# Grouped attention stage: the weighing passes of a key head spread 5, 5, 6, 5 over four steps, and the output copied at another place of ScalarE's order

## What was changed

The weighing passes are numbered 0 to 20 and dealt out by a table, 5, 5, 6 and 5 to the four steps, where before whole chunks of three passes were dealt out, 6, 6, 6 and 3. The order of the passes, their operands and their start and stop marks stay as they were. `copy_out` of a unit, which stood ahead of `highs` in step 0 of the unit after next, now stands in step 3 of the next unit, behind `highs` and ahead of the exponential; its wait for the last pass of the weighing stays.

```diff
+WEIGHED = (0, 5, 10, 16, 21)
...
-                for k in range(2 * i, min(2 * i + 2, PER)):
-                    last = matmul_parts(nc, ps[6], [value_parts[:, q % 2, s, k, :] for s in range(2)],
-                                        [probsT[:, q % 2, s, k, :, :].rearrange("p j t -> p (j t)") for s in range(2)],
-                                        k == 0, k == PER - 1)
+                for at in range(WEIGHED[i], WEIGHED[i + 1]):
+                    k, (sv, sp) = at // 3, ((0, 0), (0, 1), (1, 0))[at % 3]
+                    last = nc.tensor.matmul(ps[6], short(value_parts[:, q % 2, sv, k, :]),
+                                            short(probsT[:, q % 2, sp, k, :, :].rearrange("p j t -> p (j t)")),
+                                            start=at == 0, stop=at == 3 * PER - 1)
                 if i == QUAD - 1:
                     last.then_inc(c.sem("out_ready"), 1)
...
             for n in range(LAST + 1):
                 q, i = n // QUAD, n % QUAD
-                if q >= 2 and i == 0:
-                    copy_out(q - 2)
                 highs(n)
+                if q >= 1 and i == QUAD - 1:
+                    copy_out(q - 1)
                 if n + 2 <= LAST:
                     exp_scores(n + 2)
                 if i == 0:
                     split_values(q)
-            copy_out(QUADS - 2)
             copy_out(QUADS - 1)
```

## What the kernel has to compute

```python
def _L2_xattn_ref(hidden_states, encoder_hidden_states, attention_mask, Wq, bq, Wk, bk, Wv, bv, Wo, qn_w, kn_w):
    # NH = 16, NKV = 4, HD = 128, GROUPS = NH // NKV
    ...
    k = jnp.repeat(k, GROUPS, axis=1)
    v = jnp.repeat(v, GROUPS, axis=1)
    q = _rmsnorm(q, qn_w)
    k = _rmsnorm(k, kn_w)
    scale = 1.0 / np.sqrt(HD).astype(np.float32)
    scores = jnp.einsum('bhsd,bhed->bhse', q, k) * scale
    scores = scores + attention_mask[:, None, :, :]
    probs = jax.nn.softmax(scores.astype(jnp.float32), axis=-1).astype(q.dtype)
    out = jnp.einsum('bhse,bhed->bhsd', probs, v)
    out = out.transpose(0, 2, 1, 3).reshape(b, s, NH * HD)
    return out @ Wo
```

## The kernel as it stood

| what | value |
|---|---|
| time, median of 3 runs | 3140.8 us (3140.39 to 3143.44) |
| the profiled execution: own time, span | 3140.02 us, 3138.7 us |
| granted TensorE clock in the window 1640 to 2370 us (the stage without its ends) | 1.00 |
| busy in that window of 730 us | PE 726.88, DVE 603.32, ACT 536.78, POOL 112.43 |
| first matmul of the transposes of a step 0, and of the step 0 after it | 1986.71 and 2000.45 us, so a unit takes 13.74 us |
| one weighing pass in the chain that ended last | 0.23 us |
| first transpose to first weighing pass, step 0 and step 1 | 0.88 us (1986.71 to 1987.59) and 0.68 us (1990.29 to 1990.97) |
| copy of the outputs, ScalarE L1742, in step 0 | 1986.86 to 1987.44 us |

### Profiler output for the unedited kernel

How to read it: one execution, slowest core, us unless ns; L and a number is a source line. 1 busy time by engine, 2 the same in 40 slices (tenths; PEclk the granted TensorE clock), 3 DMA queues, 4 the chain that set the end, 5 groups by cost and what they waited for, 6 DMA issues and landing times.

```text
span 3138.7 us, 58311 instructions
## 1 busy us (share of the span) xinstructions
PE 3061.0 (98%) x20535; PEld 2470.6 (79%) x20535; DVE 2150.9 (69%) x3536; ACT 1749.0 (56%) x3133; POOL 936.5 (30%) x378
## 2 busy tenths in 40 slices
PE   8999999999999999999989999999998999999998
PEld 6888888887588888888668888888885588888754
DVE  5677677674388888888668888888884365555252
ACT  4445454453344444444257777777773199999422
POOL 4788787781033333333211111111110000000000
PEclk9999999999999999999999999999999999999999
DMA  7555555555666666666564444444432677777653
GB/s 278 180 203 186 186 206 182 188 180 183 226 200 187 187 197 188 196 185 178 164 195 118 105 108 112 111 102 111 118 84 94 218 178 188 188 187 185 206 200 138
DMA packets 471324, 535.58 MB, mean 171 GB/s; under 512 B 227552, under 2 KB 329952, under 8 KB 458272
## 3 DMA queue, kind: packets, MB, share of 16 engines
q1 hardware_dynamic: 471200, 533.99, 57.0%
HBM read 377.88 MB, written 156.01 MB: 170 GB/s over the span
## 4 chain that ended last, share of the span: by engine, by line
PE 92%; DVE 4%; ACT 2%; DMA 1%; issue 1%; POOL 0%; SPq 0%; DVEq 0%; ACTq 0%
PE banks L92 20%; PE banks L94 20%; PE banks L93 20%; PE banks L2201 7%; PE banks L2215 6%; PE banks L1587 6%; PE banks L351 2%; PE banks L388 2%; PE banks L430 2%; PE banks L601 1%; PE banks L2501 1%; PE banks L1609 1%; PE banks L873 1%; ACT scores L527 0%; PE banks L2044 0%
## 5 line engine op out<-in xcount | busy, mean ns | idle before, releaser
L905 POOL TENSOR_TENSOR rnorm<-sumsq,minus_half 128x32 f32<-128x32 f32 (+1 forms) x196 | 669.7, 3427 | 179.2 <-DVE sumsq L962 168.8
L92 PE MATMUL banks<-w,col_parts 128*128 128x512 f32 x1568 | 612.7, 391 | 0.0
L94 PE MATMUL banks<-w,col_parts 128*128 128x512 f32 x1568 | 610.7, 389 | 0.0
L93 PE MATMUL banks<-w,col_parts 128*128 128x512 f32 x1568 | 610.4, 389 | 0.0
L2272 ACT ACTIVATE probs<-banks 128x1024 f32<-128x1024 f32 x392 | 400.2, 1025 | 21.4 <-PE banks L2201 1.7
L2251 DVE CAST keysT<-turned 64x2048 fp32r<-64x2048 f32 x196 | 239.3, 1221 | 175.2 <-PE banks L2215 172.1
L94 PEld LDWEIGHTS banks<-w,col_parts 128*128 128x128 f32 x1568 | 294.3, 188 | 61.6
L93 PEld LDWEIGHTS banks<-w,col_parts 128*128 128x128 f32 x1568 | 294.4, 188 | 59.8
L92 PEld LDWEIGHTS banks<-w,col_parts 128*128 128x128 f32 x1568 | 294.4, 188 | 59.9
L1642 DVE CUSTOM_DVE_ANT_0 probs<-banks,mask 128x896 f32<-128x896 f32 x224 | 244.1, 1090 | 119.5 <-PE banks L94 111.9
L1705 POOL TENSOR_TENSOR value_parts<-values,value_parts 128x896 fp32r<-128x896 f32 x56 | 118.8, 2121 | 651.5 <-ACT value_parts L1736 651.5
(11 more groups left out here) (405 smaller groups left out, 5646.0 us busy)
## 6 DMA issues: line engine op xcount, KB each, us to landing
weight_ring<-in_weights SPq DMA_DIRECT2D x98, 1024.0 KB, 4.9
rows<-in_ctx_rows SPq DMA_DIRECT2D x196, 256.0 KB, 3.2
narrow_keys<-turned SPq DMA_DIRECT2D x98, 512.0 KB, 2.9
grouped_keys<-turned SPq DMA_DIRECT2D x392, 128.0 KB, 2.1
keysT<-grouped_keys SPq DMA_DIRECT2D x56, 896.0 KB, 6.5
turned<-narrow_keys SPq DMA_DIRECT2D x196, 256.0 KB, 4.0
raw_cols<-in_ctxT_chunks SPq DMA_DIRECT2D x194, 256.0 KB, 3.3
narrow_values<-values SPq DMA_DIRECT2D x98, 272.0 KB, 2.1
```

Of the source, the lines that this page charges most:

```text
L92: nc.tensor.matmul(out, short(sh), short(mh), start=start, stop=False)
L93: nc.tensor.matmul(out, short(sh), short(ml), start=False, stop=False)
L94: return nc.tensor.matmul(out, short(sl), short(mh), start=False, stop=stop)
L905: nc.gpsimd.tensor_tensor(rnorm[p][:, :], sumsq[p][:, :], core.minus_half[:, 0:heads], ALU.pow).then_inc(c.sem("rnorm_ready"), 1)
```

## A guess before measuring

The prediction took the list through ScalarE, GpSimd and VectorE, 7.43 us from step 0's transposes to step 2's, to bound the unit. Step 3's 0.28 us less 0.03 gave +0.25, times 55 about +14 us: 3154.5 us, range 3135 to 3161.

## Measured

The kernel needs nearly the same time, 0.38% more.

The changed kernel takes 3152.61 us (median, 3150.07 to 3154.93) beside 3140.59 us of the kernel before (median of six runs): 12.0 us slower, ratio 1.0038 (95% interval 1.0027 to 1.0048). The profiled execution took 3151.56 us, its span is 3150.2 us.

The account below looks back on a forecast made before the run.

Parts of the forecast that it names:

- two small losses around step 0: At step 0: transposes 0.18 us late behind low parts, first weighing pass about 0.2 us late behind the output copy; both removed.
- a wait ahead of step 2: Before step 2's transposes: the 0.46 us of two passes and the copy's 0.2 us all turn into waiting.
- the 0.66 us of the forecast: Steps 0 and 1: 0.46 us for a pass less each and 0.2 us for the copy, all becoming waiting.
- one pair of ends: Ahead of step 2: the negated maximum, 1.12 us long, ends with GpSimd's subtraction at 1992.92, so GpSimd holds it.
- the sum: Whole unit: step 3 is 0.28 us longer, less perhaps 0.03 us; net +0.25 us, times 55 about +14 us.
- the list from step 0 to step 2: Step 0's transposes to step 2's, through ScalarE, GpSimd and VectorE: 7.43 us, however few passes TensorE has between.
- a smoother start of step 0: At step 0: perhaps 0.03 us a unit taken off the 0.28 us by which step 3 gets longer.
- The other side: Step 1's negated maximum doesn't wait for GpSimd: unit 0.38 us shorter, 21 us in all, to 3120 us; chance of faster 0.15.

## Afterwards

### Why the prediction of a slower kernel came true

The main cause: the change took weighing passes out of steps 0 and 1 of a unit (one key head in one group of context rows; four steps, 56 units in all), where the time is set by a list that runs through ScalarE, GpSimd and VectorE, and put two of them into step 3, where TensorE's own time sets the end. In that list VectorE's negated maximum, one value a row, is held until GpSimd's subtraction (the low parts of the values) ends; behind it come the low parts of the exponentials, which free the banks for step 2's transposes. The list takes 7.43 us from step 0's transposes to step 2's before the change and 7.39 us after it; TensorE needs only about 6.8 us of that now and waits the rest. Step 3 went from 2.89 to 3.17 us. The unit went from 13.74 to 13.97 us. Over 52 to 56 units that makes 12.0 to 12.9 us; 12.0 us were measured.

Point by point:

- That the change removes two small losses around step 0, 0.18 us of the transposes' waiting for low parts and some 0.2 us of the first weighing pass's waiting for the output copy, was right. The transposes of step 0 now follow the scores after 0.21 us, and the copy is done 0.46 us before step 0 begins. That it is the earlier copy that removes the second was only half so: with the new passes and the copy in its old place, the first pass followed the first transpose by 0.68 us too, and the kernel took 3152.93 us, as with the whole change. With the copy moved alone the first weighing pass came 0.17 us earlier, and the kernel took 3141.58 us, no different from before (ratio 1.0002, 0.9992 to 1.0011).
- That all of the gain in steps 0 and 1 turns into a wait ahead of step 2 was right. The wait in the timeline is 0.61 us; step 1 has a pass less and is 0.37 us longer. That is, to 0.01 us, the 0.66 us of the forecast (two passes, 0.46 us, and the copy's 0.2 us), less the 0.04 us by which the list got shorter.
- That the wait comes from the negated maximum, held until GpSimd's subtraction ends, was argued from one pair of ends (1992.92 and 1992.91 us) and is now shown from two sides. With GpSimd's subtraction cut to one chunk of seven, which leaves out the low parts of the other six, the changed kernel took 3120.32 us. With the subtraction whole and only the form of the negated maximum changed, from two tensor inputs in SBUF to one and a pointer scalar (one value a row, given as an operand), it took 3117.62 us, the negated maximum's time beside the subtraction 0.21 us and not 1.49.
- That the kernel before loses next to nothing by this hold was in the sum without being said: it has TensorE arrive at step 2 when the low parts are done. With the subtraction cut short the kernel before took 3138.64 us, 2 us less, and its steps 0 and 1 still 7.43 us.
- The sum was a little too high: +0.25 us a unit, times 55 units, and so +14 us were forecast, +0.23 and +12.0 came. The term that was off is the list from step 0 to step 2. The forecast took off 0.03 us in all for a smoother start of step 0; the list itself became 0.04 us shorter, and step 2 another 0.01. These are hundredths, about as much as one unit differs from the next.
- The other side, a gain of 21 us if the negated maximum doesn't wait for GpSimd, did not happen, but its price was about right: with the hold taken away in either way, the division 5, 5, 6, 5 is 21 to 22 us faster than the kernel before.

That the place of the passes counts, and not how even they are, shows in a division of 6, 6, 5, 4, with the copy in its new place: 3131.47 us, 8 us faster than before. It leaves the 12 passes where the list gives them room and takes one from step 2 to step 3, which used to end in a wait of 0.18 us.

The Trainium skill states on its page "SBUF — State Buffer", section "Who interferes with whom", that a VectorE instruction with two SBUF inputs contends with a GpSimd instruction that reads SBUF, and that one with at most one SBUF input, outside the two-port modes, does not contend. The same page of the Trainium skill, section "SBUF: two separate sides", says that of two such instructions the first to start has the shared port pair for the whole instruction and the other is blocked. The traces here agree, with GpSimd the first to start each time: 1.12, 1.27 or 1.49 us for the two-input form, by how early it came, and in every one of 55 units of the kernel before and of the changed one its end lay within 0.03 us of the end of the subtraction; 0.21 us for the form with one tensor input; and 1.15 us, as elsewhere, for the two low parts with one input in PSUM.

### What to carry to other kernels

Before work is levelled between the steps of a loop, find for each step what ends last, and level only among the steps that the same engine sets: a pass taken out of a step that waits for another engine is not a gain, and where TensorE's own work sets the step it is paid for (here 0.28 us for two passes, after 0.18 us of waiting that they filled). A busy share of 99.6% for TensorE (726.88 of 730 us) didn't mean that TensorE alone set the time; a list through three other engines was as long as its work in two of the four steps, 7.43 us. And a tiny instruction with a long duration in the rows, 1.1 us for one value a row, is to be asked whose end it shares.

### What was not expected of the hardware

That the two-input form was held fitted the rows; how completely a pointer scalar frees it was open. The old negated maximum, read from SBUF as a pointer scalar, took 0.21 us in the midst of GpSimd's 2.13 us, against 0.16 us for the two-input form when it was not held. No run parts the number of tensor inputs from the change of instruction, scalar_tensor_tensor to tensor_scalar, that came with it. In the profile, the wait that the hold caused was put down to ScalarE's exponential, in the waits of the kernel after as well (columns: engine, line, what it waited for, us in total, times, longest):

```profile
PEld banks L1588 <- ACT probs L1718: 41.8, 52, 0.8
...
PE banks L1588 <- ACT probs L1718: 23.5, 52, 0.5
```

VectorE's low parts and ScalarE's exponential both come right behind the same held instruction, so their ends lie 0.1 us apart, and the later one is named though the transposes of step 2 don't need it.
